# A decoder layer on one core: all adds ahead of tanh on VectorE, the early weight splits on GpSimd

**Profiler page.** How to read it: one execution, slowest core, us unless ns; L and a number is a source line. 1 busy time by engine, 2 the same in 40 slices (tenths; PEclk the granted TensorE clock), 3 DMA queues, 4 the chain that set the end, 5 groups by cost and what they waited for, 6 DMA issues and landing times.

```text
span 265.2 us, 3952 instructions
## 1 busy us (share of the span) xinstructions
PE 222.7 (84%) x1308; PEld 157.2 (59%) x1308; DVE 188.8 (71%) x471; ACT 148.4 (56%) x158; POOL 131.7 (50%) x157
## 2 busy tenths in 40 slices
PE   7579963679835869795899969899999999999984
PEld 6369741434201264364368536688787888888873
DVE  2718899975996498579799995389987555554442
ACT  1410137499377138893789768396546555554521
POOL 3151399584535296999405250533655244455200
PEclk9968997595975797999799999999999999999999
DMA  4730000103000000010002303033303322222021
GB/s 109 169 98 4 0 0 0 42 1 99 0 4 0 0 0 4 0 40 0 0 25 76 100 0 101 0 99 101 99 5 97 100 77 95 75 77 86 10 59 40
DMA packets 17231, 12.55 MB, mean 47 GB/s; under 512 B 1479, under 2 KB 17197, under 8 KB 17213
## 3 DMA queue, kind: packets, MB, share of 16 engines
q1 hardware_dynamic: 16429, 11.97, 15.5%
q10 hardware_dynamic: 576, 0.26, 0.3%
q0 software_dynamic: 208, 0.09, 0.3%
HBM read 11.80 MB, written 0.52 MB: 46 GB/s over the span
## 4 chain that ended last, share of the span: by engine, by line
PE 46%; DVE 38%; issue 6%; POOL 4%; ACT 4%; DMA 1%; DVEq 0%; POOLq 0%; ACTq 0%
PE bank L582 23%; DVE ring L934 18%; PE bank L725 7%; PE bank L644 7%; DVE h L854 3%; POOL rstd L349 2%; PE bank L574 2%; DVE stats L842 2%; PE bank L611 1%; PE bank L621 1%; DVE x L911 1%; DVE we L1002 1%; DMA x_sb<-in_x_dram 1%; PE bank L593 1%; DVE we L1000 1%
## 5 line engine op out<-in xcount | busy, mean ns | idle before, releaser
L482 ACT ACTIVATE ring<-ring 128x4096 f32<-128x4096 f32 (+1 forms) x20 | 69.4, 3492 | 15.7 <-DVE ring L934 14.0
L340 POOL TENSOR_SCALAR ring<-FT,txtT 128x512 f32<-128x512 f32 x65 | 51.4, 808 | 12.5 <-DVE FT L925 7.8
L934 DVE TENSOR_SCALAR ring<-FT,txtT 128x512 f32<-128x512 f32 x89 | 56.2, 700 | 1.3 <-PE bank L644 1.2
L644 PE MATMUL bank<-ring,w_pad 128*32 128x512 f32 x308 | 47.3, 713 | 10.2 <-ACT ring L482 10.2
L370 POOL TENSOR_SCALAR w_hi<-raw_w 128x512 fp32r<-128x512 f32 x32 | 20.9, 652 | 64.2 <-PE bank L582 64.2
L1025 DVE SCALAR_TENSOR_TENSOR z<-bank,cols,x2b 128x512 f32<-128x512 f32 x32 | 23.4, 747 | 30.9 <-ACT x2b L512 30.7
L372 POOL TENSOR_TENSOR w_lo<-raw_w,w_hi 128x512 fp32r<-128x512 f32 x32 | 41.4, 1295 | 2.7
L725 PE MATMUL bank<-w_sb,s 128*128 128x128 f32 x240 | 29.4, 276 | 3.4 <-DVE acc L1040 2.5
L725 PEld LDWEIGHTS bank<-w_sb,s 128*128 128x128 f32 x240 | 28.9, 192 | 5.6 <-issue 4.6
L524 ACT ACTIVATE s<-bank,cols 128x512 f32<-128x512 f32 x32 | 21.4, 685 | 18.2 <-PE bank L582 18.1
L512 ACT ACTIVATE x2b<-bank,cols 128x512 f32<-128x512 f32 x32 | 21.5, 685 | 16.5 <-PE bank L582 16.3
(11 more groups left out here) (149 smaller groups left out, 291.8 us busy)
## 6 DMA issues: line engine op xcount, KB each, us to landing
raw_w<-in_L_ffn_w_dram SPq DMA_DIRECT2D x32, 128.0 KB, 2.1
raw_w<-in_L_ffn_wg_dram SPq DMA_DIRECT2D x16, 256.0 KB, 2.8
w_sb<-in_L_ffn_w_dram SPq DMA_DIRECT2D x16, 128.0 KB, 2.1
x_sb<-in_x_dram SPq DMA_DIRECT2D x2, 256.0 KB, 5.1
out_dram<-acc SPq DMA_DIRECT2D x1, 256.0 KB, 2.5
out_dram<-acc SPq DMA_DIRECT2D x2, 128.0 KB, 1.8
mask_i<-in_mask_BxS_ik_dram POOLq DMA_DIRECT2D x1, 77.0 KB, 4.3
ctx_sb<-in_ctx_dram SPq DMA_DIRECT2D x1, 77.0 KB
```

The costliest lines, as they stand in the source:

```text
L340: last = nc.gpsimd.tensor_scalar(ring[:, slot, i, :], FT[:, b, :], txtT[:, b * T + t0 + i:b * T + t0 + i + 1], 1.0, ALU.add, ALU.mult)
L482: nc.scalar.activation(ring[:, slot, 0:n, :], ring[:, slot, 0:n, :], ACT.Tanh)\
L644: mm = nc.tensor.matmul(bank[7][q * QW:(q + 1) * QW, :], w_pad[:, QW - 1 - row:2 * QW - 1 - row], ring[:, slot, i, :], start=(row == 0), s ...
L934: last = nc.vector.tensor_scalar(ring[:, slot, i, :], FT[:, b, :], txtT[:, b * T + t0 + i:b * T + t0 + i + 1], None, ALU.add)
```

**Starting point.**

| | before |
|---|---|
| median of three runs | 264.71 us |
| span of the profiled execution | 265.2 us |
| TensorE busy | 222.7 us (84%) |
| VectorE busy | 188.8 us (71%) |
| ScalarE busy | 148.4 us (56%) |
| GpSimd busy | 131.7 us (50%) |
| adds on VectorE (L934) | 89, 56.2 us |
| adds on GpSimd (L340) | 65, 51.4 us |
| tanh of the groups (L482) | 20, 69.4 us |
| chain that ended last | TensorE 46%, VectorE 38% |

**Computes.**

```python
x = x + attn(layernorm(x))                       # linear attention, layer norm inside
# cross-attention, with features = layernorm(x): (2, 512, 128), context (2, 77, 128)
h = tanh(txt_proj[:, None, :, :] + feat_proj[:, :, None, :] + b)     # (2, 512, 77, 128)
rho = einsum('bftd,d->bft', h, w[:, 0]) + (1 - q_mask) * NEG
att = softmax(rho, axis=-1)
txt_h = einsum('bft,btd->bfd', att, ctx)
x = x + tanh(txt_h @ Wcw.T + bcw) * features + tanh(txt_h @ Wcb.T + bcb)
x = x + moe(layernorm(x))                        # 8 experts, top 2, three products each
```

**Modification.** VectorE makes all adds of all groups. GpSimd makes none; after the layer-norm steps of the first sequence it prepares the row sums of the second, splits the router's weights and then those of expert 0 and the first part of expert 1 without a pause, and takes the remaining powers for the layer norms. VectorE's list gains group 10 at the head of the second batch, group 14 ahead of the first expert's product, and group 15 at its first place between experts. ScalarE waits for VectorE alone.

```diff
 # GpSimd
-            pool.wait_ge(copied["FT"], 1)
-            pool.wait_ge(v["txt"], 1)
-            for g in range(AHEAD):
-                add_group(g)
             attention_rows(1)
-            for g in range(GROUPS):
-                if g + AHEAD < GROUPS:
-                    add_group(g + AHEAD)
-                if g == 0:
-                    pool.wait_ge(gate_in, 48)
-                    split(gate_hi[:], gate_lo[:], gate_sb[:], router_split)
-                if g == 1:
-                    split_up(0)
-                if g == 2:
-                    split_wg(0)
-                if g == 3:
-                    split_up(1)
-                for _ in {5, 7} & set(attention_at[g]):
-                    rstd_of()
-            pool.wait_ge(copied["FT"], 2)
-            add_group(GROUPS)
-            add_group(GROUPS + 1)
-            add_group(GROUPS + 2)
+            pool.wait_ge(gate_in, 48)
+            split(gate_hi[:], gate_lo[:], gate_sb[:], router_split)
+            split_up(0)
+            split_wg(0)
+            split_up(1)
             rstd_of()
-            add_group(GROUPS + 3)
-            add_group(GROUPS + 4)
+            rstd_of()
+            rstd_of()
 
             for n in range(1, B * E):
                 if n == (END + 3) // 2 + 2:
                     rstd_of()
                 split_wg(n)
-                if n == 1:
-                    add_group(LATE)
                 if n + 1 < B * E:
                     split_up(n + 1)
...
 # ScalarE, tanh_group
-                if on_pool(g) < n:
-                    act.wait_ge(v["added"], vector_groups(g))
-                if on_pool(g):
-                    act.wait_ge(pool_added, pool_groups(g))
+                act.wait_ge(v["added"], g + 1)
...
 # VectorE, add_group and its calls
-                for i in range(n - on_pool(g)):
+                for i in range(n):
...
             dve.wait_ge(copied["FT"], 2)
+            add_group(GROUPS)
             add_group(GROUPS + 1)
             add_group(GROUPS + 2)
             cross_end(0, 0)
...
             add_group(GROUPS + 3)
             cross_end(0, 5)
             cross_end(0, 6)
+            add_group(GROUPS + 4)
             glu(0, 0, 0)
             cross_end(0, 7)
 
             def between(place):
                 for g in groups_at(place + 1):
-                    if on_pool(g) < GROUP:
-                        add_group(g)
+                    add_group(g)
```

More of the change, by code:

```diff
@@ L37 @@
 PAD = -3e38
-ON_POOL = 3
 PAIR = 2
@@ L175, in decoder_layer_program @@
         w3_in = [sem(f"w3_in{h}") for h in range(PAIR)]
-        pool_hi, up_split, wg_split, router_split, pool_added = (
-            sem(n) for n in ("pool_hi", "up_split", "wg_split", "router_split", "pool_added"))
+        pool_hi, up_split, wg_split, router_split = (
+            sem(n) for n in ("pool_hi", "up_split", "wg_split", "router_split"))
         out_stored = sem("out_stored")
@@ L200, in text_group @@
             return b, FIRST + (k - 1) * GROUP if k else 0, GROUP if k else FIRST, g % RING
-        second_on_pool = {0: FIRST, 1: 5, 2: 5, 3: 5, 4: GROUP, 5: GROUP}
-        def on_pool(g):
-            if g == 0:
[L208 to L217, removed]
         LATE = GROUPS + 5
@@ L332, in _ @@
             pool.wait_ge(consts_ready, 2)
[L334 to L343, removed]
             def rstd_of():
```

**Effect.** Run time went up by 3.0%.

The changed kernel takes 272.4 us (median of four executions, 270.75 to 272.43) against 264.49 us (262.38 to 265.55): the ratio is 1.030, with an interval of 1.025 to 1.036. The change makes the kernel slower by about 8 us. Some executions of a kernel fall in a slower state: the medians in this text are over all executions, the ratios leave out the slow ones.

The account below looks back on a forecast made before the run. VectorE's time was taken to bound the kernel until about 158 us, TensorE after that. The terms 2.3 + 0 + 4.0 - 1.5 + 0.3 - 4.0 + 2.9 = +4.0 gave 268.7 us, between 263.5 and 272.5.

Parts of the forecast that it names:

- The forecast's +4.0 us: Sum of all terms, from the head of the first batch to group 15: slower by 4.0 us, so 268.7 us.
- The head of the first batch: VectorE makes 29 adds instead of 18, beside 9.3 us of GpSimd's work: 17 us against 14.7, +2.3 us.
- The rest of the batch: Later in the first batch, two longer groups and two layer-norm steps freed from contention cancel: about 0.
- The head of the second batch: Ahead of the softmax, 21 adds (8.6 us) instead of 6 (4.65 us): +4.0 us; freer steps behind them: -1.5 us.
- Group 13 with its layer norm: Next group after the second batch's head: 8 adds for 3, less a freer layer norm, +0.3 us.
- The routing weights: In the second batch, nine instructions shrink from 5.9 to 1.9 us: -4.0 us, if no split falls there.
- Group 15: Its adds move to VectorE ahead of the bias product: +2.9 us.
- Everything behind group 15: Steps after group 15's adds: the sum has no term for them.

**Why the prediction was right, and where it was too small.**

The prediction was 268.7 us, slower by 4.0 us, and a range from 263.5 to 272.5 us. The kernel takes 272.4 us, slower by 8 us: the direction was right, the size was half of what came, and the time lies only 0.1 us inside the range. That it lies inside owes something to luck.

In what follows, groups 0 to 9 of the adds are the first batch and groups 10 to 19 the second; a split is GpSimd's work on the weights of a later expert; FT is what the adds of a batch read, so the FT of the second sequence marks the end of the first batch.

The main cause is the second batch. With groups 10 to 15 alone on VectorE the kernel took 271.0 us, a ratio of 1.028 (1.021 to 1.034), while with groups 0 to 9 and the early splits alone it took 266.7 us, 1.008 (1.003 to 1.012). There VectorE's adds are 43% of the chain that ended last (between 87 and 130 us; 11% before), and two things lengthen it. First, 15 more adds stand ahead of the softmax. Second, splits of later experts run just while VectorE makes the adds of groups 13 and 15. With these splits held back those adds took 3.25 us a group, as eight adds alone do, and the kernel fell from 272.4 to 269.2 us; with the 15 adds given back to GpSimd as well it fell to 266.4 us. In ratios the steps are 1.030, 1.019 and 1.009, about 3 us each, with intervals that just touch. The profiles agree: VectorE reaches the second expert, behind group 15, 98.1, 94.4 and 91.4 us after its first add.

The forecast's +4.0 us stand in the profiles of the kernel before and the changed one at just that place (+4.2 us, behind group 15), but by errors that cancel: the first batch came out lower than its term and group 15 higher. The other 3.2 us of these profiles arise behind it, where the prediction put nothing.

Point by point, with what the traces show:

- The head of the first batch: 29 adds beside 9.3 us of GpSimd's work were to cost 2.3 us. They took 17.7 us instead of 14.7, so 3.0 us. The rest of the batch was to be neutral; by these two profiles it gave 4 us back by the FT of the second sequence (-1.1 us in all). But the granted clock between 60 and 92 us was 0.70 before and 0.84 after, and in a profile with the first batch unchanged and the clock at 0.79 FT came 2.1 us earlier; against that one the changed batch is 1.0 us late. With this batch alone changed some 2 us remain at the end, as forecast, if not by the way forecast.
- The head of the second batch: 4.0 us for 21 adds instead of 6, less 1.5 us for freer steps behind them. Measured were 3.75 us (8.40 less 4.65) and 1.7 us. These sizes were right.
- Group 13 with its layer norm: +0.3 us was forecast. The adds and what they delay came to +3.2 us, and the layer norm gave 1.6 us back (2.72 to 1.10 us): +1.6 us. The split that fell on the adds, 4.63 us instead of 3.25, is the difference.
- The routing weights: -4.0 us was forecast. From the first step behind the exponential to the end they took 6.7 us before and 2.5 us after: -4.2 us. Right.
- Group 15: +2.9 us was forecast, from eight adds by themselves. They took 5.99 us. This is the term that was most in error: the prediction made its gain on the routing depend on no split falling there, and did not ask what a split would do to the adds of group 15, which stand right behind the routing. The splits stayed where they were (92.8 us after the first add, 91.9 us before); the routing ended before them, and the adds came to stand beside them.
- Everything behind group 15 was put at nothing, TensorE's clock with it. By the adds of group 19 the profiles show another 1.7 us. TensorE idled for 6.5 us, its granted clock stood at 0.50 to 0.55 for some 10 us, and twelve products of an expert took 5.26 us instead of 2.96; 1.1 of the 1.7 us pass there, between the adds of groups 16 and 17. With extra products in that idle time the clock was back at 1.00, but the median was 271.8 us, a ratio of 1.034 (1.025 to 1.042): not the main cause. What it is worth, up to some 2 us, stays open.
- Behind group 19 another 1.5 us came, from a second stretch at the lower clock (0.83 and 0.82 between 160 and 170 us, 1.00 before). Of the eight profiles four show it, and from the adds of group 19 to the end these take 115.3 us and the others 113.6 to 113.7 us. It came with the first batch alone changed and not with the second alone. What decides whether it comes was not tried, and whether the other executions have it is not known.

That GpSimd's work slows VectorE's adds was read correctly from the traces: 0.41 us for an add alone, 0.75 us (5.99 over 8) beside splits, while the copy of h0 and the two z instructions, which read from PSUM, took as long beside GpSimd as alone (0.67 and 0.68 us, 1.40 us both times). The Trainium skill, SBUF — State Buffer, section SBUF: two separate sides, states that VectorE and GpSimd share one pair of SBUF ports: whichever starts first of a GpSimd instruction and a VectorE instruction that needs the pair (in one of its two-port modes, or with two SBUF inputs beside a GpSimd instruction that reads SBUF) holds it for the whole instruction, and the other waits. The traces agree that some VectorE instructions are slowed beside GpSimd and others not; which mode the adds ran in they don't show.

Not shown is where exactly the 2 us of the first batch arise. In its profile the kernel with that batch alone changed is 1.0 us late at the end of the batch, against the profile with the unchanged batch and the clock at 0.79, and it has the slower clock behind group 19, worth 1.6 us; that is one execution each. With the changed kernel's first splits held behind the first 29 adds the kernel took 273.3 us, no less than the changed one. In its profile those adds were 6 us shorter and the next group 4 us longer, but a kernel without that hold showed the same two lengths.

**What to carry to other kernels.**

Moving work from one engine to another changes what runs beside what, on both: here one split came 8 us earlier and fell on adds, and another stayed and had adds come to stand beside it. Before forecasting, lay the remaining work on the timeline anew and see which instructions fall together. Here the 21 adds of groups 13 to 15, moved to VectorE, cost nothing that the runs can tell once GpSimd's splits were kept away from them (1.009 against 1.008), and 15 others, ahead of the softmax in VectorE's list, cost about 3 us. Where two engines hinder each other, place the flexible one's work under instructions that it doesn't slow, with a wait if need be.

**What was not expected of the hardware.**

Which of the two engines waits is not fixed. In the changed kernel's profile the first 29 adds took 17.71 us and GpSimd's first row sum beside them 1.39 us. In two other profiles, one of them with the same list on both engines at that place, the adds ran undisturbed and the row sum took over 12 us (VectorE's timeline, then GpSimd's, of the kernel with the later splits held and the head of the second batch shared):

```profile
31.00 11.58 DVE L921 TENSOR_SCALAR ring<-FT,txtT 128x512 f32<-128x512 f32 x29
...
31.23 12.47 POOL L355 TENSOR_TENSOR h0bo<-h,ln_rows 128x512 f32<-128x512 f32 x1 [1.30 <-DVE h L841]
```

The row sum starts 0.23 us after the first add in both cases and ends 1.39 or 12.47 us later: 29 adds in a row can hold GpSimd off until the last of them is done, and in another execution they don't. The same came later in the kernel with TensorE kept busy, where one half of a split took 4.30 us instead of 1.36 us, while VectorE made the adds of group 18 in 3.25 us instead of 5.79 us:

```profile
144.88 3.25 DVE L886 TENSOR_SCALAR ring<-FT,txtT 128x512 f32<-128x512 f32 x8
...
144.98 4.30 POOL L344 TENSOR_TENSOR w_lo<-raw_w,w_hi 128x512 fp32r<-128x512 f32 x1
```

What decides between the two was not tried.
